# Row maxima subtracted in two halves of 64 rows, the last raw scores in two other PSUM banks, and a reordered opening

### What does this kernel compute?

```python
xc = x.reshape(B, Hc, r, Wc, r, C).mean(axis=(2, 4))     # 16 windows of 4x4 tokens
attn = jnp.einsum('bhqd,bhkd->bhqk', q, k) * scale       # coarse scores, window by window
_, indices = jax.lax.top_k(attn, topk)                   # four windows chosen per query window
xo = jnp.einsum('bhqk,bhkd->bhqd', softmax(attn), v)     # coarse output
...
a2 = jnp.einsum('bhnqd,bhnkd->bhnqk', Qw, Kg) * scale    # fine scores against the chosen windows
a2 = jax.nn.softmax(a2, axis=-1)
yo = jnp.einsum('bhnqk,bhnkd->bhnqd', a2, Vg)
...
z = 0.5 * dwconv(repeat(xo)) + 0.5 * yo
```

### What was edited?

Six things are changed:

- The maxima of a pair are subtracted by eight matmuls instead of four. Each has 64 rows as its contraction and streams only those 64 columns of `neg_ident` (twice, once for each chunk of keys). `lower(t, 0)` does for each head the half of rows that is the other head's, `lower(t, 1)` the head's own, behind a wait for the end of the first.
- The raw scores of the last pair go to banks 6 and 7. They are issued before `scores_b(1)`, once the coarse output and the values have been read from those banks.
- The coarse output is scaled on ScalarE and masked on GpSimd instead of both on VectorE, and its replication comes after `scores_b(3)`.
- The first fillers: nine and a half-size one instead of ten full ones, and a quarter-size one between the two turns.
- TensorE's order at the start: the pooled projections come first, and the coarse scores ahead of the last projection of group 0.
- Several memsets move between GpSimd and VectorE; three that GpSimd did stand ahead of the maxima on VectorE. The coarse maximum is negated on GpSimd.

```diff
-WARM_START, WARM_EPS, WARM_RSTD, ... = 8, 1, 1, ...
+WARM_START, WARM_RSTD, ... = 9, 1, ...
-        SCORE_A, SCORE_B, PV = (0, 1, 4, 5, 2, 3, 2, 3), (0, 1, 4, 5, 0, 1, 2, 3), (7, 4)
+        SCORE_A, SCORE_B, PV = (0, 1, 4, 5, 2, 3, 6, 7), (0, 1, 4, 5, 0, 1, 2, 3), (7, 4)
...
 # GpSimd
+            nc.gpsimd.memset(w_hi[:, 0, :, :].bitcast(F32), 0.0).then_inc(w_zero, 1)
+            pool.wait_ge(top_done, 1)
+            nc.gpsimd.tensor_scalar(top_neg[:, :], top[:, 0:1], -COARSE_SCALE, None, ALU.mult).then_inc(top_neg_done, 1)
-            nc.gpsimd.memset(z_mid[:, :, :], 0.0).then_inc(pool_set, 1)
-            nc.gpsimd.memset(z_left[:, :, :], 0.0).then_inc(pool_set, 1)
-            nc.gpsimd.memset(g_prob[:, :, :], -1.0).then_inc(pool_set, 1)
+            pool.wait_ge(xo_scaled, 1)
+            pool.wait_ge(ind_in, 16)
+            nc.gpsimd.tensor_tensor(xo_diag[:, :, :], xo_own[:, :, :], own_head.unsqueeze(2).to_broadcast([P, HEADS, D]),
+                                    ALU.mult).then_inc(xo_done, 1)
...
 # ScalarE, after stacked(3)
+            act.wait_ge(ec_rec_done, 1)
+            act.wait_ge(xo_psum, 1)
+            nc.scalar.activation(xo_own[:, :, :].rearrange("p h d -> p (h d)"), bank(COARSE)[:, 0:C], ACT.Identity,
+                                 scale=ec_rec[:, 0:1]).then_inc(xo_scaled, 1)
...
 # VectorE
-            nc.vector.tensor_scalar(top_neg[:, :], top[:, 0:1], -COARSE_SCALE, None, ALU.mult).then_inc(top_neg_done, 1)
...
+            dve.wait_ge(ec_done, 1)
+            nc.vector.reciprocal(ec_rec[:, :], ec_sum[:, :]).then_inc(ec_rec_done, 1)
+            nc.vector.memset(z_mid[:, :, :], 0.0).then_inc(z_zero, 1)
+            nc.vector.memset(z_left[:, :, :], 0.0).then_inc(z_zero, 1)
+            nc.vector.memset(g_prob[:, :, :], -1.0).then_inc(g_set, 1)
-            for t in range(PAIRS - 1):
+            for t in range(PAIRS):
                 maxima(2 * t, 2)
-            (reciprocal and scalar_tensor_tensor of xo_diag, then maxima(HEADS - 2, 2))
...
 # TensorE
             keep_warm(WARM_START, WARM_FIRST)
-            pe.wait_ge(eps_done, 1)
-            keep_warm(WARM_EPS, WARM_FIRST)
             pe.wait_ge(rstd_done, 1)
-            keep_warm(WARM_RSTD, WARM_FIRST)
+            keep_warm(WARM_RSTD, WARM_FIRST, 2)
...
-            keep_warm(WARM_TURN, WARM_FIRST)
+            keep_warm(WARM_TURN, WARM_FIRST, 1)
...
-            pe.wait_ge(t_split, CHUNKS)
-            project(0, w_hi, t_hi, first=True)
             (the two pooled projections)
+            pe.wait_ge(t_split, CHUNKS)
+            project(0, w_hi, t_hi, first=True)
             project(0, w_lo, t_hi)
-            pe.wait_ge(t_parts, 1)
-            project(0, w_hi, t_lo)
             (the coarse scores)
+            pe.wait_ge(t_parts, 1)
+            project(0, w_hi, t_lo)
...
+            def lower(t, own):
+                for c in range(CHUNKS):
+                    for h in (2 * t, 2 * t + 1):
+                        at = HALF * ((h + 1 - own) % 2)
+                        dst = bank(SCORE_B[h]).rearrange("p (c q) -> p c q", c=CHUNKS)
+                        ins = nc.tensor.matmul(dst[:, :, P * c + at:P * c + at + HALF], row_max[at:at + HALF, h, c:c + 1].to_broadcast([HALF, P]),
+                                               neg_ident[at:at + HALF, at:at + HALF].unsqueeze(1).to_broadcast([HALF, CHUNKS, HALF]),
+                                               start=(c == 0 and not own), stop=False, skip_group_check=True)
+                        if c == CHUNKS - 1 and not own:
+                            ins.then_inc(half_lowered, 1)
             def scores_b(t):
-                for h in (2 * t, 2 * t + 1):
-                    dst = bank(SCORE_B[h]).rearrange("p (c q) -> p c q", c=CHUNKS)
-                    for c in range(CHUNKS):
-                        nc.tensor.matmul(dst[:, :, P * c:P * c + P], row_max[:, h, c:c + 1].to_broadcast([P, P]),
-                                         neg_ident[:, :].unsqueeze(1).to_broadcast([P, CHUNKS, P]),
-                                         start=(c == 0), stop=False, skip_group_check=True)
+                pe.wait_ge(half_lowered, 2 * t + 2)
+                lower(t, 1)
...
             pe.wait_ge(a_max, 2)
+            lower(0, 0)
             scores_b(0)
             pe.wait_ge(a_max, 4)
+            lower(1, 0)
+            pe.wait_ge(xo_scaled, 1)
+            pe.wait_ge(v_ready, 1)
+            scores_a(3)
             scores_b(1)
             pe.wait_ge(a_max, 6)
-            scores_a(3)
             pe.wait_ge(exp_done, 2)
+            lower(2, 0)
             scores_b(2)
+            pe.wait_ge(a_max, HEADS)
+            lower(3, 0)
+            scores_b(3)
             (the two replication matmuls, rep_psum)
-            pe.wait_ge(a_max, HEADS)
-            scores_b(3)
-            pe.wait_ge(v_ready, 1)
             weigh(0, 0)
```

More of the change, by code:

```diff
@@ L53 @@
 ACT_STEP = (1, 7)
-WARM_START, WARM_EPS, WARM_RSTD, WARM_TURN, WARM_HEAD, WARM_MAP, WARM_NORM, WARM_NORM_LAST, WARM_ROUND = 8, 1, 1, 1, 1, 1, 5, 2, 1
+WARM_START, WARM_RSTD, WARM_TURN, WARM_HEAD, WARM_MAP, WARM_NORM, WARM_NORM_LAST, WARM_ROUND = 9, 1, 1, 1, 1, 5, 2, 1
 TAPS_A = P // NWIN
@@ L138, in metaformer_image @@
         ecT = sb("ecT", [NWIN, P])
-        xo_diag = sb("xo_diag", [P, HEADS, D])
+        xo_own, xo_diag = [sb(f"xo_{n}", [P, HEADS, D]) for n in ("own", "diag")]
         up_a = sb("up_a", [P, C])
@@ L200, in metaformer_image @@
         ones_set, ident_set = sem("ones_set"), sem("ident_set")
+        z_zero, g_set = sem("z_zero"), sem("g_set")
         pow_set, pool_set, dve_set, coarse_set = sem("pow_set"), sem("pool_set"), sem("dve_set"), sem("coarse_set")
@@ L210, in metaformer_image @@
         ec_done, ec_rec_done, ecT_psum, ecT_done = sem("ec_done"), sem("ec_rec_done"), sem("ecT_psum"), sem("ecT_done")
-        xo_psum, xo_done, rep_psum, up_a_done = [sem(n) for n in ("xo_psum", "xo_done", "rep_psum", "up_a_done")]
+        xo_psum, xo_scaled, xo_done, rep_psum, up_a_done = [sem(n) for n in ("xo_psum", "xo_scaled", "xo_done", "rep_psum", "up_a_done")]
         kq_psum, kq_hi, kq_low, stack_psum, kq_ready = [sem(n) for n in ("kq_psum", "kq_hi", "kq_low", "stack_psum", "kq_ready")]
@@ L215, in metaformer_image @@
         a_psum, a_max = sem("a_psum"), sem("a_max")
-        b_psum, exp_done = sem("b_psum"), sem("exp_done")
+        half_lowered, b_psum, exp_done = [sem(n) for n in ("half_lowered", "b_psum", "exp_done")]
         pv_psum, pv_copied_first, pv_copied, pvT_psum, den_done, fine_done = [sem(n) for n in ("pv_psum", "pv_copied_first", "pv_copied", "pvT_psum", "den_done", "fine_done")]
@@ L267, in _ @@
             nc.gpsimd.memset(ones_tile[:, :], 1.0).then_inc(ones_set, 1)
-            nc.gpsimd.memset(half_power[:, :], -0.5).then_inc(pow_set, 1)
             pool.wait_ge(ones_set, 1)
@@ L271, in _ @@
                                     channel_multiplier=1).then_inc(ident_set, 1)
+            nc.gpsimd.memset(w_hi[:, 0, :, :].bitcast(F32), 0.0).then_inc(w_zero, 1)
             nc.gpsimd.memset(w_lo[:, :, :, :].bitcast(F32), 0.0).then_inc(w_zero, 1)
             nc.gpsimd.memset(mask[:, :, :], 0.0).then_inc(pool_set, 1)
-            nc.gpsimd.memset(euler[:, :, :], EULER).then_inc(pow_set, 1)
             nc.gpsimd.memset(v_aug[:, :, :, :], 2.0).then_inc(pool_set, 1)
@@ L291, in _ @@
                 nc.gpsimd.tensor_scalar(x_mid[:, c, 0:C], xs[:, c, :], mean_var[:, c, 0:1], None, ALU.subtract).then_inc(x_centred, 1)
-            nc.gpsimd.memset(x_mid[:, :, AT_EPS:AT_EPS + 1], (C * LN2_EPS) ** 0.5).then_inc(x_columns, 1)
             nc.gpsimd.tensor_copy(x_mid[:, :, AT_MEAN:COLS], mean_var[:, :, 0:1]).then_inc(x_columns, 1)
-            nc.gpsimd.memset(pw_mid[:, AT_EPS:AT_EPS + 1], 0.0).then_inc(pw_column, 1)
-            nc.gpsimd.memset(z_mid[:, :, :], 0.0).then_inc(pool_set, 1)
-            nc.gpsimd.memset(z_left[:, :, :], 0.0).then_inc(pool_set, 1)
-            nc.gpsimd.memset(g_prob[:, :, :], -1.0).then_inc(pool_set, 1)
+            pool.wait_ge(xo_scaled, 1)
+            pool.wait_ge(ind_in, 16)
+            nc.gpsimd.tensor_tensor(xo_diag[:, :, :], xo_own[:, :, :], own_head.unsqueeze(2).to_broadcast([P, HEADS, D]),
+                                    ALU.mult).then_inc(xo_done, 1)
             pool.wait_ge(small_in, 16)
@@ L362, in _ @@
             rounded(1)
+            act.wait_ge(chosen_done, 1)
             act.wait_ge(top_neg_done, 1)
@@ L382, in _ @@
             act.wait_ge(z_psum, 1)
-            act.wait_ge(pool_set, 4)
+            act.wait_ge(z_zero, 2)
             nc.scalar.activation(z_mid[:, 1:1 + CROWS, :], bank(ZMAP[0])[0:C, 0:P].rearrange("c (i j) -> c i j", j=SIDE), ACT.Copy).then_inc(z_done, 1)
@@ L414, in _ @@
         def _(dve):
-            for n in (1, 0):
-                nc.vector.memset(w_hi[:, n, :, :].bitcast(F32), 0.0).then_inc(w_zero, 1)
+            nc.vector.memset(w_hi[:, 1, :, :].bitcast(F32), 0.0).then_inc(w_zero, 1)
```

(8 more changed lines are left out.)

### Where does the old version spend its time?

The page is one execution under the profiler, slowest core; times in us unless marked ns, Lnnn a source line. Parts: engine busy times, 40 slices in busy tenths (PEclk is TensorE's granted clock), DMA queues, the critical chain, the costliest instruction groups (busy, mean ns, idle before and its releaser), DMA issues.

```text
span 41.1 us, 862 instructions; the slowest of 8 cores (40.3 to 41.1 us)
## 1 busy us (share of the span) xinstructions
PE 37.6 (92%) x290; PEld 29.1 (71%) x290; DVE 25.3 (62%) x94; ACT 20.4 (50%) x54; POOL 18.6 (45%) x41
## 2 busy tenths in 40 slices
PE   1999999997999999999999999999999999999700
PEld 1242376994867778676379899745999999999500
DVE  1868665489849997930426399075520789996500
ACT  0396022476688069775630399616594345433000
POOL 4993761994000899999999100460069000000000
DMA  0150699898899700000000000000000000000021
GB/s 0 24 160 0 132 85 117 215 270 245 271 266 290 173 16 16 0 0 0 0 0 0 8 0 0 0 8 0 16 0 0 0 0 0 0 0 0 0 53 42
DMA packets 1828, 2.47 MB, mean 60 GB/s; under 512 B 720, under 2 KB 1584, under 8 KB 1824
## 3 DMA queue, kind: packets, MB, share of 16 engines
q1 hardware_dynamic: 1616, 2.34, 25.3%
q10 hardware_dynamic: 208, 0.09, 0.7%
HBM read 2.33 MB, written 0.10 MB: 59 GB/s over the span
## 4 chain that ended last, share of the span: by engine, by line
PE 88%; DVE 5%; issue 1%
PE ps L633 17%; PE ps L862 12%; PE ps L723 6%; PE ps L819 5%; PE ps L738 5%; PE ps L850 4%; PE ps L729 4%; PE ps L713 4%; PE ps L853 4%; PE ps L851 3%; PE ps L671 3%; PE ps L664 3%; PE ps L791 2%; DVE kq_part L473 2%; PE ps L746 1%; PE ps L673 1%
## 5 line engine op out<-in xcount | busy, mean ns | idle before, releaser
L633 PE MATMUL ps<-const-bfloat16-1.0 128*128 128x512 bf16 x21 | 8.0, 509 | 0.8 <-PEq L975 0.8
L862 PE MATMUL ps<-w_sb,hid 128*128 128x96 f32 x48 | 6.6, 269 | 0.0
L411 ACT ACTIVATE hid<-ps 128x256 f32<-128x256 f32 x12 | 4.5, 384 | 3.8 <-PE ps L853 3.7
L862 PEld LDWEIGHTS ps<-w_sb,hid 128*128 128x128 f32 x48 | 6.2, 191 | 0.0
L356 ACT ACTIVATE probs<-ps 128x512 f32<-128x512 f32 (+1 forms) x10 | 4.5, 512 | 2.4 <-PE ps L729 2.4
L492 DVE TENSOR_REDUCE row_max<-ps 128x4 fp32r<-128x1024 f32 x4 | 4.7, 1220 | 0.8 <-PE ps L713 0.8
L633 PEld LDWEIGHTS ps<-const-bfloat16-1.0 128*128 128x128 bf16 x21 | 2.6, 128 | 3.7 <-issue 2.5
L850 PE MATMUL ps<-t_hi,w_hi 97*128 97x256 f32 x12 | 4.2, 354 | 0.0
L313 POOL TENSOR_TENSOR w_lo<-w_sb,w_hi 97x384 fp32r<-97x384 f32 x4 | 4.0, 1001 | 0.3
L851 PE MATMUL ps<-t_hi,w_lo 97*128 97x256 f32 x12 | 3.3, 280 | 0.0
L853 PE MATMUL ps<-t_lo,w_hi 97*128 97x256 f32 x12 | 3.2, 283 | 0.0
(11 more groups left out here) (161 smaller groups left out, 81.9 us busy)
## 6 DMA issues: line engine op xcount, KB each, us to landing
w_sb<-in_w SPq DMA_DIRECT2D x1, 672.0 KB, 7.8
w_sb<-in_w SPq DMA_DIRECT2D x1, 576.0 KB, 8.5
upc_sb<-in_upc SPq DMA_DIRECT2D x1, 248.0 KB, 4.7
b_sb<-in_b SPq DMA_DIRECT2D x1, 192.0 KB, 8.6
choose_b<-in_choose SPq DMA_DIRECT2D x1, 112.0 KB, 3.0
ind_b<-in_ind SPq DMA_DIRECT2D x1, 104.0 KB, 2.4
small_sb<-in_small SPq DMA_DIRECT2D x1, 103.7 KB, 3.7
out<-acc SPq DMA_DIRECT2D x2, 48.0 KB, 1.6
```

Source lines behind the costliest of these rows:

```text
L411: nc.scalar.activation(hid[:, n, :], bank(UP[n % len(UP)])[:, 0:TOK], ACT.Gelu).then_inc(hid_done, 1)
L633: nc.tensor.matmul(bank(k)[:, 0:blocks * P], ones(P), ones(blocks * P), start=True, stop=True)
L862: ins = nc.tensor.matmul(bank(Y[e][c])[:, C * c:C * c + C], hid[:, n, P * c:P * c + P], w2_sb[:, n, :], start=(j == 0 and (c == 0 or Y[e][ ...
```

### How fast was the old version?

| What | Value |
|---|---|
| Median of 3 runs | 43.24 us (43.20 to 43.25) |
| The profiled execution: its time | 43.12 us |
| The profiled execution: its span, slowest core | 41.1 us (all cores 40.3 to 41.1) |
| Granted TensorE clock, all cores | 1.0 |
| PE busy (TensorE matmul) | 37.6 us, 92% |
| PEld busy (weight load) | 29.1 us, 71% |
| DVE busy (VectorE) | 25.3 us, 62% |
| ACT busy (ScalarE) | 20.4 us, 50% |
| POOL busy (GpSimd) | 18.6 us, 45% |

### Did it help?

The kernel now needs 2.6% less time.

The changed kernel takes 42.17 us (median of four executions, 42.03 to 42.20) against 43.25 us for the kernel before, run beside it: a ratio of 0.9744, with a 95% interval of 0.9725 to 0.9763. It is 1.08 us faster. Ratios, and times where nothing else is said, leave out executions that took over 1.5% longer while a core had lost granted clock.

What follows compares the result with a forecast made beforehand. From 4.4 to 21 us TensorE is nearly always occupied, paced in turn by the opening, VectorE's maxima and ScalarE's exponentials. Weighting ending near 20.0 instead of 20.85 us gives 0.85 us less: 42.4 us, between 41.95 and 43.0 us.

Steps and rivals of the forecast that it cites:

- The opening: TensorE's start: shorter fillers bring projections some 0.4 us forward, earlier coarse scores the mask another 0.2 us; first scores 0.6 us earlier.
- VectorE's memsets: Ahead of VectorE's first maximum: three clears, 0.65 us with the reciprocal, let the maxima start only about 0.25 us earlier.
- The fourth maximum: VectorE in the scores: with banks 6 and 7 all four maxima run in a row, ending near 16.4 us, 1 us earlier.
- The last exponential: ScalarE ahead of the last weighting matmuls: exponentials run without gaps and end near 18.9 us, not 20.16 us.
- The halves: Subtraction on TensorE: eight half-column matmuls take 0.43 to 0.6 us against 0.66 us; with drains, no net gain or 0.1 us a pair.
- The wait between the halves: Within a pair's subtraction on TensorE: about 0.15 us of draining in the three pairs where the wait follows at once.
- The weighting: End of TensorE's score and weighting work: near 20.0 us instead of 20.85 us, with small idle stretches.
- TensorE's work in the scores: From 12.9 us on: 2.2 us subtraction with drains, then 1.7, 0.4, 0.7, and 1.7 us weighting without its waits.
- The way to the slow side: Subtraction: each small matmul pays a 0.13 us weight load, a pair takes 1.1 us, TensorE loses 1.7 us: 43.9 us; slower 0.08.
- The sum of 0.85 us: Whole kernel: weighting ends 0.85 us earlier, everything behind it unchanged, giving 42.4 us; faster 0.88.

Runs made afterwards that it cites:

- the kernel with the moves alone: Kernel before with only memsets and negated coarse maximum moved, coarse output scaled on ScalarE and masked on GpSimd: 42.90 us, ratio 0.9922.
- a kernel with this gap filled: Changed kernel with the last pair's raw scores in banks 2 and 3 behind the third maximum, replication ahead of the last pair: 42.40 us (three of four).

### Why was the prediction right in its sum and wrong in its parts?

The time was forecast at 42.4 us and measured at 42.17 us, in the range. Three things make up the 1.08 us. The shorter opening on the slowest core is the largest and the main cause. Two kernels had the new banks and the new order of the scores, with the subtraction whole, and differed only in the opening: with the new fillers and order the longest span was 40.60 us and the time 42.34 us, with the old ones 41.10 and 42.85 us, so it is worth 0.50 us. Second is the score stage, 0.29 us on every core: from the first stack matmul to the end of the weighting it takes 10.52 instead of 10.81 us. Third, 0.27 us lie outside the spans, and came with the memsets and the negated coarse maximum: moving these alone made the kernel 0.28 us faster with unchanged spans.

**The opening was to bring the projections 0.4 us forward and the first scores 0.6 us.** The step failed as put. On the slowest core the projections started at 6.88 us instead of 6.60 us, and the first stack matmul came 0.31 us earlier. The fillers did save what was cut: up to the second turn, 0.22 us for the half-size filler and 0.31 us for the quarter-size one, both at the slow pace of 0.43 us for 512 columns. But the pace of that core doubled later than in the kernel before, so that the full filler behind the second pooling took 0.43 instead of 0.23 us, and two small projections, which now go first, ran at the slow pace too. The forecast had no term for this pace: how late a core gets to the double one differs between cores and executions, and the slowest core sets the time. Over the executions, putting back the fillers alone cost 0.33 us of time; putting back the order alone cost 0.08 us, within the noise; both together cost 0.50 us of span. With the old order the first stack matmul waits for the mask chain on VectorE, with the new one for TensorE's own work.

**VectorE's memsets were to hold back the maxima.** They do, and it doesn't matter. The maxima started 0.16 us earlier instead of the 0.25 us forecast, but with those memsets alone moved the score stage took 10.82 us against 10.81 us. In the changed kernel the first subtraction waited for TensorE's own raw scores of the third pair, not for a maximum.

**The fourth maximum was to end near 16.4 us, 1 us earlier.** It ended at 16.40 us. But that microsecond was not gained: TensorE takes the maximum up only at 16.86 us, held by the exponentials of the first two heads (done at 15.51 us) and then by its own work. The last exponential ended at 19.10 us, where 18.9 us was forecast. So the fourth maximum is no longer what TensorE waits for; the exponentials and TensorE's own work are.

**The halves were to bring no more than 0.1 us a pair.** By the pair that is right: subtraction and scores of the last pair take 0.99 us in halves, against 1.09 us in the chain of the kernel before (and 1.17 us whole, behind a wait, with full matmuls put back alone). What was missed is that the halves and the new order need each other. Against 10.87 us for the kernel with the moves alone, the score stage takes 10.87 us with halves in the old order, 10.77 us with the new order and banks and whole subtractions, and 10.52 us with both. Whole, the second pair's subtraction keeps the last raw scores back by 0.66 us and the fourth maximum ends last again; in halves, only 0.25 us stand ahead of them, and the drain of the first half is filled by those raw scores.

The wait between the halves was mis-sized: put at 0.15 us, it costs about 0.26 us in the last pair (0.04 us of waiting and 0.44 us for the four matmuls behind it, against 0.22 us for the four ahead of it), and the subtraction takes 0.71 us in the place of 0.66 us. What makes up for it is the four score matmuls behind, which stand in the chain for 0.29 us and no longer for 0.43 us. Matmuls of 64 rows start in pairs, one for each half of the rows (the scores of the last pair in the kernel before at 18.41 and 18.41, then at 18.63 and 18.64 us). The Trainium skill, "TensorE: Matmul & The Clock Gate", section "Step-by-step: what each phase is for", says that a weight load is pulled ahead of running matmuls when the row groups don't conflict, or when it goes to the background weight buffer. The trace of the kernel before agrees for matmuls of 128 rows as well: the four weight loads of the last subtraction run from 17.75 to 18.28 us, its four matmuls from 17.75 to 18.48 us. So this doesn't explain why four of 128 rows and 256 columns take 0.66 us and four of 64 rows 0.43 us; the cause stays open.

**The weighting was to end near 20.0 us.** It ended at 20.24 us, 0.61 us earlier than before. TensorE's work in the scores began on time (12.91 us, forecast 12.9), but up to the end of the weighting took 7.33 us, and not the 7.1 us forecast (7.64 us before). The way to the slow side, 0.13 us for every small matmul, didn't come: eight of them take 0.71 to 0.94 us with their waits, not 1.1 us. (The 43.9 us given for that way don't follow from its terms either: 42.4 and 1.7 us make 44.1 us. And a weight load of the subtraction takes 0.19 us in the profile before, not 0.13 us; it runs beside the matmuls.)

**The sum of 0.85 us** is near the 0.80 us by which the spans shrank, by errors that offset each other, which is luck: the forecast let TensorE's score work start 0.3 us earlier and take 0.55 us less, and the runs show 0.50 us from the opening and 0.29 us in the score stage. The 0.27 us outside the spans were in no term. They came with the moved memsets and the negation; by what mechanism wasn't tried: whether it is a particular one of them, the shorter instruction list of GpSimd, or where instructions lie.

### What carries over to other kernels?

Look at the opening on every core, and compare the slowest ones: a filler costs twice as much on a core that is still at 1.2 GHz, and the slowest core is the time. Before counting a wait that goes away, ask which wait ends next: the fourth maximum came 1.04 us earlier and the stage gained 0.29 us. Test parts of a reordering together as well as alone, since here neither the halved subtraction nor the new order of the scores was worth more than 0.10 us without the other.

### What was not expected of the hardware?

Cores of one execution differ in when TensorE's pace doubles. In the kernel before, ten matmuls of 512 columns that start at 0.83 us end at 5.26 us on two cores and between 4.6 and 4.9 us on six; each takes 0.43 us at first and 0.22 us later.

With the last raw scores put back into their old banks, TensorE, otherwise busy, stood idle for 0.43 us ahead of the last pair on all eight cores. One core had, within 2 us, a granted clock of 0.61 for 2 us and 0.77 for 4 us more, and the weighting took 3.38 instead of 1.81 us; seven kept the full clock. At least one core lost clock in all four executions of that kernel (mean 0.959 or less), but one did also in one of four of a kernel with this gap filled (46.08 us against 42.40 us), so that the gap is the cause isn't shown.

Device time less the longest span is steady for a kernel (1.94 to 2.06 us in all 30 executions of the kernel before) and still not the same for all: 1.67 to 1.77 us when nothing but memsets and one small operation moved between VectorE and GpSimd, or those and the coarse output.
